# Register tables read in groups of four words, and sort inputs loaded as 112 + 15 rows

### Which function is being tuned?

```python
agg = segment_sum(x[src], dst); mean = agg / max(deg, 1)         # layer 0, then dense, batch norm
...
red = segment_sum(h[src] + relvectors[edge_type_16], dst)         # layer 1, then a GRU cell
...
out = relu(segment_sum(xw[src, edge_type_32] * edge_weight1, dst))  # layer 2, xw by 32 relations
...
scores = einsum('phi,phi->ph', q[src], k[dst]) / sqrt(32)         # layer 3: attention over edges,
w = softmax of scores by src; att = segment_sum(w * v[dst], src)   # then an FFN
```

### What does the change do?

```diff
--- before.py
+++ after.py
@@ -251,7 +251,7 @@
         by_rel = Sort(1, A["dst"], A["src"], A["edge_type_32"], 5, A["edge_weight1"].rearrange("e a -> (e a)"), 4, NCH, far_to)
         by_src = Sort(2, A["src"], A["dst"], None, 4, None, 7, N3, far_to)
         sorts = [by_dst, by_rel, by_src]
-        n_loads = [32 * sum(len(t.loads()) for t in sorts[:k + 1]) for k in range(3)]
+        n_loads = [48 * sum(len(t.loads()) for t in sorts[:k + 1]) for k in range(3)]
         kept_d = {}
         for s in (by_src, by_rel):
             kept_d[s] = {"idx": dram(f"idx{s.nth}_d", (P, NCK), I32), "keyf": dram(f"keyf{s.nth}_d", (P, NCK)),
@@ -263,11 +263,14 @@
         def swapped_before(s):
             return sum(len(swaps) * (4 if t.weight is None else 8) * 16 for t in sorts[:s.nth])
 
+        EVEN = 112
+
         def sort_loads_sp(sp, s):
             last_row, tail = P - 1, E - (P - 1) * FE
             sp.wait_ge(s.cleared, s.nth + 1)
             for arr, to in s.loads():
-                sp.dma_start(to[0:last_row, 0:FE], arr[0:last_row * FE].rearrange("(p f) -> p f", f=FE)).then_inc(s.loaded, 16)
+                for lo, hi in ((0, EVEN), (EVEN, last_row)):
+                    sp.dma_start(to[lo:hi, 0:FE], arr[lo * FE:hi * FE].rearrange("(p f) -> p f", f=FE)).then_inc(s.loaded, 16)
                 sp.dma_start(to[last_row:P, 0:tail], arr[last_row * FE:E].rearrange("(a f) -> a f", a=1)).then_inc(s.loaded, 16)
 
         def sort_swap_act(act, s, n):
@@ -645,8 +648,8 @@
         def sum_dve(dve, layer, behind, budget, to_end, rel):
             V = nc.vector
             width = D + (1 if layer == 0 else T16)
-            at = [None] * G1
-            of = [None] * G1
+            at = [None] * GRP
+            of = [None] * GRP
             rel.moves_after[layer] = []
             spent, crossing = 0.0, False
             V.memset(big1[:, :], 0.0).then_inc(zeroed, 1)
@@ -654,20 +657,20 @@
             for q in range(NQ + G1):
                 k = q % G1
                 if q < NQ:
-                    if k == 0:
-                        of[:] = load_group(mybir.EngineType.DVE, chunk_i, q, G1, NCK - 1)
+                    if q % GRP == 0:
+                        of[:min(GRP, NQ - q)] = load_group(mybir.EngineType.DVE, chunk_i, q, min(GRP, NQ - q), NCK - 1)
                     if q >= G1:
                         dve.wait_ge(e["mm"], layer * NQ + q - G1 + 1)
-                    V.tensor_scalar(ohb[:, k, :], iotab[:, :], keyf[:, bass.ds(of[k], 1)], nbase[:, q:q + 1],
+                    V.tensor_scalar(ohb[:, k, :], iotab[:, :], keyf[:, bass.ds(of[q % GRP], 1)], nbase[:, q:q + 1],
                                     ALU.subtract, ALU.is_equal).then_inc(e["oh"], 1)
                 if q >= G1:
                     qq = q - G1
-                    if k == 0:
-                        at[:] = load_group(mybir.EngineType.DVE, win_i, qq, G1, NT)
+                    if qq % GRP == 0:
+                        at[:min(GRP, NQ - qq)] = load_group(mybir.EngineType.DVE, win_i, qq, min(GRP, NQ - qq), NT)
                     dve.wait_ge(e["mm"], layer * NQ + qq + 1)
                     if qq >= 1:
                         dve.wait_ge(e["acc"], layer * NQ + qq)
-                    here = agg[:, bass.ds(at[k], 1), 0:width].rearrange("p a w -> p (a w)")
+                    here = agg[:, bass.ds(at[qq % GRP], 1), 0:width].rearrange("p a w -> p (a w)")
                     V.tensor_tensor(here, here, ps[k][:, 0:width], ALU.add).then_inc(e["acc"], 1)
                 while spent < budget * (q + 1):
                     cost = next(behind, None)
@@ -699,23 +702,23 @@
 
         def sum_pe(pe, layer):
             T = nc.tensor
-            of = [None] * G1
+            of = [None] * GRP
 
             def step(q, j, i):
-                k = j % G1
-                if k == 0:
-                    of[:] = load_group(mybir.EngineType.PE, chunk_i, q, G1, NCK - 1)
+                k, a = j % G1, q % GRP
+                if a == 0:
+                    of[:min(GRP, NQ - q)] = load_group(mybir.EngineType.PE, chunk_i, q, min(GRP, NQ - q), NCK - 1)
                 pe.wait_ge(e["oh"], layer * NQ + q + 1)
-                pe.wait_ge(e["arrived"], of[k] + layer * NCK + 1)
+                pe.wait_ge(e["arrived"], of[a] + layer * NCK + 1)
                 if past(q, G1):
                     pe.wait_ge(e["acc"], layer * NQ + q - G1 + 1)
-                slot = bass.ds(of[k] % RING, 1)
+                slot = bass.ds(of[a] % RING, 1)
                 pe.wait_ge(e["ohf"], layer * NQ + q + 1)
                 T.matmul(ps[k][:, 0:D], ohf[:, k, :], rows[:, slot, :].rearrange("p a d -> p (a d)"), start=True, stop=True)
                 if layer == 0:
                     last = T.matmul(ps[k][:, D:D + 1], ohb[:, k, :], onesb[:, 0:1], start=True, stop=True)
                 else:
-                    last = T.matmul(ps[k][:, D:D + T16], ohb[:, k, :], t16oh[:, bass.ds(of[k], 1), :].rearrange("p a t -> p (a t)"),
+                    last = T.matmul(ps[k][:, D:D + T16], ohb[:, k, :], t16oh[:, bass.ds(of[a], 1), :].rearrange("p a t -> p (a t)"),
                                     start=True, stop=True)
                 last.then_inc(e["mm"], 1)
             walk(pe, NQ, U1, 0, step, flat=True)
@@ -1516,13 +1520,14 @@
                     last.then_inc(b3["otr"], 1)
                 if live(c, 2, N3):
                     u, t = i * (R3 // 2) + (j - 2) // 2, (j - 2) // 2 % 2
-                    at = load_group(mybir.EngineType.PE, win_i, c - 2, 2, NT)
+                    if (j - 2) % GRP == 0:
+                        at[:] = load_group(mybir.EngineType.PE, win_i, c - 2, GRP, NT)
                     pe.wait_ge(l3["oht"], u + 1)
                     if past(c, 6):
                         pe.wait_ge(l3["prod"], u - 1)
                     for a in range(2):
                         last = T.matmul(ps[t][:, a * D:(a + 1) * D], ohT[:, t, a * P:(a + 1) * P],
-                                        QN[:, bass.ds(at[a], 1), :].rearrange("p a d -> p (a d)"), start=True, stop=True)
+                                        QN[:, bass.ds(at[(j - 2) % GRP + a], 1), :].rearrange("p a d -> p (a d)"), start=True, stop=True)
                     last.then_inc(l3["q"], 1)
                 if j % B3 == 8 and batch_at(c, j, i, 8) is not None:
                     b = batch_at(c, j, i, 8)
```

### What did one profiled run look like?

How to read it: one execution, slowest core, us unless ns; L and a number is a source line. 1 busy time by engine, 2 the same in 40 slices (tenths; PEclk the granted TensorE clock), 3 DMA queues, 4 the chain that set the end, 5 groups by cost and what they waited for, 6 DMA issues and landing times.

```text
span 7831.5 us, 119677 instructions
## 1 busy us (share of the span) xinstructions
PE 5394.5 (69%) x23535; PEld 3797.1 (48%) x23535; DVE 5643.8 (72%) x13697; ACT 2536.8 (32%) x8931; POOL 3719.4 (47%) x3949
## 2 busy tenths in 40 slices
PE   0147777773677767577747777699777777777798
PEld 0024444442344444233336666588655555555587
DVE  6857777736777777476379998711499999999666
ACT  0013323320222323011126666511355555555111
POOL 0057777711777766133347777500245544454111
PEclk9866667796666667688869999999889999999899
DMA  0023333322333333001145555555555555555211
GB/s 11 15 78 99 95 98 100 94 61 67 107 94 98 97 100 96 35 29 34 48 131 157 158 157 155 149 159 161 149 144 143 147 144 144 144 145 144 71 44 36
DMA packets 419172, 810.11 MB, mean 103 GB/s; under 512 B 74474, under 2 KB 267866, under 8 KB 418012
## 3 DMA queue, kind: packets, MB, share of 16 engines
q0 software_dynamic: 191488, 565.92, 26.3%
q1 hardware_dynamic: 224732, 230.95, 9.3%
q10 hardware_dynamic: 2304, 6.29, 0.3%
HBM read 680.15 MB, written 327.48 MB: 129 GB/s over the span
## 4 chain that ended last, share of the span: by engine, by line
PE 34%; DVE 32%; issue 14%; DVEq 5%; POOL 5%; DMA 4%; ACT 3%; SPq 2%; ACTq 1%; POOLq 0%
PE ps L714 7%; PE ps L1324 4%; POOL big L1210 4%; DVEq L194 4%; DVE big L1259 3%; PE ps L1550 3%; PE ps L1524 3%; DVE wreg L1643 3%; DVE ohb L661 3%; DVE big L671 2%; PE ps L1753 2%; PE ps L1770 2%; DVE big L331 2%; DVE big L332 2%; ACT big L457 2%
## 5 line engine op out<-in xcount | busy, mean ns | idle before, releaser
L714 PE MATMUL ps<-ring 128*128 x3528 | 1621.9, 595 | 872.5 <-DVE ohb L661 352.0
L714 PEld LDWEIGHTS ps<-ring 128*128 128x128 f32 x3528 | 781.5, 274 | 1374.7 <-issue 1356.1
L633 POOL DMA_INDIRECT ring<-in_x_dram,idx x832 | 834.0, 1002 | 714.9 <-DVEq L561 370.9
L695 ACT CAST ring<-ohb 128x128 f32<-128x128 bf16 x1764 | 523.4, 298 | 1864.3 <-DVE ohb L661 1830.3
L1446 POOL DMA_INDIRECT ring<-kv_d,gidx x728 | 688.5, 946 | 648.5 <-ACT gidx L1480 468.6
L633 POOL DMA_INDIRECT ring<-x_d,idx x832 | 829.0, 996 | 321.6 <-issue 229.2
L1210 POOL DMA_INDIRECT big<-x_d,idx x832 | 800.0, 962 | 349.1 <-issue 211.2
L1274 PE MATMUL ps<-big,ring 128*128 128x128 f32 x4928 | 734.9, 294 | 297.9 <-DVE big L1249 157.2
L671 DVE TENSOR_TENSOR big<-big,ps 128x257 f32 (+1 forms) x1764 | 756.7, 429 | 252.0 <-issue 87.2
L1274 PEld LDWEIGHTS ps<-big,ring 128*128 128x128 f32 x4928 | 628.7, 194 | 404.1 <-DVE big L1249 307.7
L661 DVE TENSOR_SCALAR ohb<-iotab,keyf,nbase 128x128 bf16<-128x128 bf16 x1764 | 579.8, 329 | 169.3 <-PE ps L718 80.1
(11 more groups left out here) (328 smaller groups left out, 9502.1 us busy)
## 6 DMA issues: line engine op xcount, KB each, us to landing
bas_d<-big SPq DMA_DIRECT2D x1232, 128.0 KB
att_d<-wreg SPq DMA_DIRECT2D x896, 132.0 KB
big<-bas_d SPq DMA_DIRECT2D x49, 1024.0 KB, 5.6
x_d<-ring SPq DMA_DIRECT2D x147, 128.0 KB, 1.7
ring<-in_x_dram,idx POOLq DMA_INDIRECT x832
ring<-x_d,idx POOLq DMA_INDIRECT x832
big<-x_d,idx POOLq DMA_INDIRECT x832
kv_d<-ring SPq DMA_DIRECT2D x49, 260.0 KB, 2.2
```

Source lines behind the costliest of these rows:

```text
L633: nc.gpsimd.indirect_dma_start(out=rows[:, j, :], out_offset=None, in_=table, in_offset=bass.IndirectOffsetOnAxis(ap=idx_of(c), axis=0)).t ...
L714: T.matmul(ps[k][:, 0:D], ohf[:, k, :], rows[:, slot, :].rearrange("p a d -> p (a d)"), start=True, stop=True)
```

### How long did it take before?

| | before |
|---|---|
| median of 3 runs (range), us | 7836.93 (7827.9 to 7837.15) |
| profiled execution, us / its span, us | 7833.27 / 7831.5 |
| busy of the span: PE, DVE, ACT, POOL | 69%, 72%, 32%, 47% |
| 0 to 200 us: PE busy, DVE busy, us | 0.00, 135.51 |
| 640 to 1500 us (layer 0 sums): PE, DVE, POOL busy, us | 622.41, 657.49, 637.37 |
| 5600 to 7300 us (attention): PE, DVE busy, us | 1259.73, 1562.34 |

### What was expected?

The prediction took the sorts' input loads to lie on the path and GpSimd's gathers to pace the summing loops. From 7837 us it took 108 for split loads and 15 for register loads: 7714 us, range 7665 to 7755.

### What happened to the run time?

Faster: a run takes 3.3% less time than it did.

The changed kernel takes 7581.87 us (median of 4 runs, 7566.44 to 7584.27) against 7837.04 us before (7827.9 to 7840.07): a ratio of 0.9672 with a 95% interval of [0.9655, 0.9689], 255 us less where 123 were forecast, and below the forecast range of 7665 to 7755 us. The profiled execution's span is 7582.5 us.

What follows compares the result with a forecast made beforehand.

Steps and rivals of the forecast that it cites:

- three sorts stand on the path behind loads of 127 rows: Before three sorts: engines stand still while 127-row loads hold the queue about 16 us each, on the path to the end.
- The term for the split loads, 108 us: Loads of the three sorts: about 4 us per array after splitting; gains of 40, 44 and 24 us, 108 in all.
- The second sort's wait: VectorE's wait before the second sort: falls from 59.95 to about 16 us, gain 44, which GpSimd's start also gets.
- at the third sort: Third sort, where TensorE's first step of the next stage waits 31.40 us: two loads give 12 us each, gain 24.
- the 15 us for the register loads: Two summing loops: of VectorE's 87.2 us without a releaser before its additions, cheaper but more numerous loads gain 15 us.
- GpSimd's gathers and not VectorE pace the summing loops: Summing loops: GpSimd's gathers, not VectorE, set the pace, so the register loads were counted at only 15 us of gain.
- the attention loop would gain nothing: Attention loop: TensorE's issue waits before the matmul are 8.8 us in all, mostly for VectorE, so no gain.

### Why was the prediction wrong: half of the gain was in the register loads?

The change saves 255 us (7837.04 to 7581.87) by two causes of about the same size. With the register loads alone the kernel took 7699.86 us and with the split loads alone 7697.36 us, where the whole change took 7571.85 us (these three with one more register operation for some waits, which cost nothing that can be seen). So on top of the other, the split is worth 128 us and the register loads 126 us; each by itself saves 132 to 135 us of that chip's 7832.04 us before.

- That three sorts stand on the path behind loads of 127 rows, 16 us each, was right. These loads ran on one of 16 DMA engines (share 0.06, 26 GB/s); as 112 and 15 rows, with the weights' loads behind them, the engines' share was 0.92, at 262 GB/s. With 113 and 14 rows in place of 112 and 15, nothing else changed, the kernel took 115 us more, and an array 14 us again: it is the division of the rows over the engines that counts, not that there are two requests. The Trainium skill states this on the page "DMA: Bandwidth & Descriptors", in the section "Why a DMA increments its semaphore by 16 and not by 1": a transfer runs on the largest number of engines up to 16 that divides the slowest dimension of both its sides, and 127 partitions go to one. This case's traces agree, for 127 as for 113 (16 and 14 us for an array, at a share of 0.06).
- The term for the split loads, 108 us, was somewhat small. The second sort's wait was taken to fall to 16 us and fell to nothing, since its loads end under a memset of 11.89 us on VectorE; and at the third sort 30 us came in place of 24.
- The step that failed is the 15 us for the register loads, which measured 126. The prediction counted what the list of waits shows without a releaser in front of VectorE's additions, 87.2 us, and held that little of it would come back. But more of the loads' time was in that list under another name. When a register load ends, the engine goes on, and the idle time before its next instruction is put down to a semaphore, here TensorE's: VectorE's two gaps of 1.16 and 1.10 us, at the two loads that it makes once in six pieces, were called waits for TensorE. The instructions of the loading line show the loads themselves: 588 on VectorE at 0.81 or 1.41 us, 652 us in the two loops, against 884 at 0.34 us, 303 us, after.
- The reason given for so small a term, that GpSimd's gathers and not VectorE pace the summing loops, was wrong before the change and is true after it. In 900 us of the first loop before, TensorE waited 206 us for VectorE and 4.0 us for gathered rows, and GpSimd waited 51.7 us for TensorE; after, TensorE waited 4.0 us for VectorE and 263.0 us for gathered rows, and GpSimd 12.2 us for TensorE, at most 0.3 us at a time. Besides the one wait of 56.5 us at the second sort, GpSimd waited about 61 us for TensorE in the first loop (117.8 us in all) and 89.8 us in the second. These 151 us bounded what a faster VectorE and TensorE could give, and stood in the lists before. The two loops gained 44 + 56 = 100 us, and now go at the pace of 832 gathers, one every 1.31 us.
- That the attention loop would gain nothing was wrong by a little: with its loads put back alone the kernel took 20 us more, and VectorE's waits for the matmul concerned rose from 35.4 to 56.3 us. The prediction looked at TensorE's idle time in front of that matmul, 8.8 us. The idle time in front of the weight loads of the same matmul, 57.0 us with the loads put back and 24.8 us without, did show it.
- Of the 100 us in the summing loops, about 63 come from where the words begin. With groups of four that begin two words off, the loads take 0.96 us in place of 0.34 and the two loops 1111 and 1112 us in place of 1077 and 1083. The other 40 or so come with groups of four even off by two, although their loads take more time in all (426 against 326 us per layer on VectorE). It may be that two loads in one piece, 2.2 us together, starve TensorE, and that single ones two pieces apart do so less; no run tells that apart, so it stays open. Two more things are open. Every run changed VectorE's and TensorE's loads in these loops together: that TensorE waited for VectorE before and hardly after points to VectorE's, but no run parts them. And TensorE's granted clock in the loops rose with the change of the register loads, from 0.69 and 0.66 to 0.73 and 0.75; whether that helped or only followed, no run shows.

### What carries over to other kernels?

Look for register loads in the trace by the line that makes them, with count and duration, before trusting the list of waits: the idle time behind a load can bear the name of a semaphore that came earlier. Where tables are read into registers, read four words at a time from a multiple of four. For a load whose row count has no divisor from 2 to 16, as 127 and 113 here, compare its GB/s with that of its neighbours, and cut it into a part that divides evenly over the 16 DMA engines and a small rest. An engine that paces a loop hardly waits for the others; add up the waits that it has, and that is the most that faster others can still give (151 us here, of which 100 came).

### What did the hardware show that was not expected?

A register load from SBUF took, by its words: one word 0.28 us (GpSimd); two words 0.54 us (TensorE); four from a multiple of four 0.33 to 0.34 us (TensorE, VectorE); four that begin two words off 0.96 to 1.0 us (the same two engines); six 0.81 to 0.82 or 1.41 to 1.48 us in turn, as every second group of six begins at a multiple of four. The short ones are those: TensorE's group from piece 6 took 1.48 us and its next, from piece 12, 0.83 us.

So a word costs about 0.235 us more, (1.48 - 0.54) / 4 on TensorE, except that four words at the beginning of a load, from a multiple of four, go as one; two single words more then make the 0.81 us of a six. Six words that begin two words off have such a four at their end, and gain nothing by it.

The Trainium skill's page "Runtime: NRT & Kernel Launch", section "Instruction fetch mechanics", gives about 200 ns per register even in bulk, and elsewhere on the page such loads are described as loads from HBM. The loads from SBUF off a multiple of four come near to that, at about 0.235 us a word, and the four from a multiple of four, at 0.34 us together, do not.
